# A four-layer graph network on one core: coefficient weights formed by TensorE, a feed-forward block in split products, logits in two row groups, new orders

### What does this kernel compute?

```python
x = _layernorm(x + gat(x))      # layer 0
x = _layernorm(x + gnn_1(x))    # layer 1: deg * (x Wi + b) + adj (x Wj)
x = _layernorm(x + attn(x))     # layer 2: 8 heads of 32, masked softmax
x = _layernorm(x + gnn_3(x))    # layer 3: as layer 1

# gat: four heads, then an output layer of the same form, then a feed-forward block
Wh = einsum('bnf,hfo->bhno', x, W)
f1, f2 = Wh . a[:, :O], Wh . a[:, O:]
e = leaky(f1[..., :, None] + f2[..., None, :]); e = where(adj > 0, e, NEG_INF)
head = softmax(e) @ Wh
h = concat(elu(heads)); out = elu(the same with W_out, a_out)
y = relu(out @ w1 + b1) @ w2 + b2 + out
return layernorm(y) * gamma + beta
```

### What does the change do?

1. The products W a are formed by TensorE, from transposed weights that the host passes in besides the plain ones; VectorE only copies the result out of PSUM and splits it.
2. All weights are loaded into the buffer that later holds their lower part, through two queues, and set-up is cut into small steps placed in the engines' orders; a wait for a weight stands at its first use.
3. The feed-forward block's weights, its input and its hidden layer are split: 12 split products of 256 columns for the first half; 12 of 256 and 8 of 128 columns, by an identity in float32r, for the second.
4. The output layer's logits: the coefficients are copied at columns 0 and 32, so that its two products run in two row groups, into two PSUM banks.
5. The orders of all engines and the bank rotation are new; the iteration boundary is moved, so a batch now spans five iterations on TensorE. The load of xt is released by the last read of the buffer's lower half.
6. The variance's epsilon is added by ScalarE instead of VectorE. PT3, the number of transposed attention buffers, is 5 instead of 6.

```diff
+            def s_wa():
+                pe.wait_ge(loaded_turned, 16 * N_TURNED)
+                for k in range(K):
+                    for h in range(H):
+                        at = 2 * (k * H + h)
+                        for o in range(K):
+                            ins = nc.tensor.matmul(coefficient_bank[:, at:at + 2],
+                                                   turned_heads[o][:, h * D + k * P:h * D + (k + 1) * P], a_cols[:, o, h],
+                                                   start=(o == 0), stop=(o == K - 1))
+                ins.then_inc(wa_full, 1)
...
-            def coefficient_weights(src, k, a, cols):
-
-                for half in range(2):
-                    step(nc.vector.tensor_tensor_reduce(junk[half], src, a[half], 1.0, 0.0, ALU.mult, ALU.add,
-                                                        cols[:, k, half:half + 1]), back=1)
...
             def pairs_2(b):
+
                 wait(pe, banks.was_read("f2", b))
-                wait(pe, banks.vacant("e2_", b))
-                for t in range(T):
-                    ins = nc.tensor.matmul(banks.half("e2_")[:, t], g2_query[0:2, rows_cut(t)], g2_key[0:2, :],
-                                           start=True, stop=True, tile_position=(0, 0))
-                ins.then_inc(banks.filled("e2_", b)[0], 1)
+                for t, tile in enumerate(("e2a", "e2b")):
+                    wait(pe, banks.vacant(tile, b))
+                for t, tile in enumerate(("e2a", "e2b")):
+                    at = 32 * t
+                    nc.tensor.matmul(banks.ap(tile)[:, 0:N], g2_query[at:at + 2, rows_cut(t)], g2_key[at:at + 2, :],
+                                     start=True, stop=True, tile_position=(at, 0)).then_inc(banks.filled(tile, b)[0], 1)
...
             def feed_forward_1(b):
+                if b == 0:
+                    pe.wait_ge(ff_lo, 2)
                 wait(pe, banks.was_read("av_", b))
+                pe.wait_ge(elu2_lo, b + 1)
                 wait(pe, banks.vacant("hid", b))
                 for m in range(K):
-                    for k in range(K):
-                        ins = nc.tensor.matmul(banks.half("hid")[:, m], w1_s[:, k, rows_cut(m)], out2_t[:, k],
-                                               start=(k == 0), stop=(k == K - 1))
+                    ins = product3(banks.half("hid")[:, m], parts(w1_h, w1_l, rows_cut(m)), parts(out2_h, out2_l))
                 ins.then_inc(banks.filled("hid", b)[0], 1)
 
             def feed_forward_2(b):
 
-                wait(pe, banks.was_read("hid", b))
+                if b == 0:
+                    pe.wait_ge(ff_hi, 3)
+                pe.wait_ge(hidden_lo, b + 1)
                 wait(pe, banks.vacant("y", b))
                 for t in range(T):
-                    for c in range(K):
-                        part = banks.half("y")[:, t, rows_cut(c)]
-                        for k in range(K):
-                            nc.tensor.matmul(part, hid[:, k, rows_cut(t)], w2_s[:, k, rows_cut(c)],
-                                             start=(k == 0), stop=False)
-                        ins = nc.tensor.matmul(part, out2_t[:, c, rows_cut(t)], ident[:], start=False, stop=True)
+                    product3(banks.half("y")[:, t], parts(hid_h, hid_l, rows_cut(t)), parts(w2_h, w2_l), stop=False)
+                    for part in (out2_h, out2_l):
+                        for c in range(K):
+                            ins = nc.tensor.matmul(banks.half("y")[:, t, rows_cut(c)], part[:, c, rows_cut(t)], ident_r[:],
+                                                   start=False, stop=part is out2_l and c == K - 1)
                 ins.then_inc(banks.filled("y", b)[0], 1)
...
+            def elu_lower_2(b):
+                pool.wait_ge(elu2_hi, b + 1)
+                nc.gpsimd.tensor_tensor(out2_l[:], out2_t[:], out2_h[:].bitcast(F32), ALU.subtract).then_inc(elu2_lo, 1)
...
+            def elu_upper_2(b):
+                wait(act, banks.was_read("av_", b))
+                upper(out2_h[:], out2_t[:], elu2_hi)
+
+            def hidden_upper(b):
+                wait(act, banks.was_read("hid", b))
+                upper(hid_h[:], p2[:], hidden_hi)
...
+            def hidden_lower(b):
+                dve.wait_ge(hidden_hi, b + 1)
+                nc.vector.tensor_tensor(hid_l[:], p2[:], hid_h[:].bitcast(F32), ALU.subtract).then_inc(hidden_lo, 1)
...
+            def variance(b, i):
+                if b == 0:
+                    act.wait_ge(pool_setup, 2)
+                act.wait_ge(mean_ready[i], b + 1)
+                nc.scalar.activation(var_eps[:, i], mean_var[:, i, :, 1], ACT.Identity, bias=eps[:, 0:1]).then_inc(var_ready[i], 1)
```

More of the change, by code:

```diff
@@ L187, in build @@
[L187 to L191, removed]
+        coefficient_bank = banks.bank[6]
@@ new lines, in build @@
+        loaded_wh = [sem(f"loaded_wh{part}") for part in range(2)]
+        loaded_turned, loaded_adj, loaded_out, loaded_ff, loaded_l1, loaded_qkv, loaded_l3 = (
+            sem(n) for n in ("loaded_turned", "loaded_adj", "loaded_out", "loaded_ff", "loaded_l1", "loaded_qkv", "loaded_l3"))
+        N_WH, N_TURNED, N_ADJ, N_OUT, N_FF, N_L1, N_QKV, N_L3 = 2, 3, 3, 6, 6, 3, 4, 2
+        wh_hi, wh_lo, wa_full, wa_ready = sem("wh_hi"), sem("wh_lo"), sem("wa_full"), sem("wa_ready")
+        out_hi, out_lo, wa2_full, wa2_ready = sem("out_hi"), sem("out_lo"), sem("wa2_full"), sem("wa2_ready")
@@ L213, in build @@
         stats_step = [sem(f"stats_step{i}") for i in range(5)]
+        mean_ready = [sem(f"mean_ready{i}") for i in range(5)]
         var_ready = [sem(f"var_ready{i}") for i in range(5)]
@@ L227, in on, with once @@
                 step(i - shift, *args)
-        def once(i, first, step):
+        def once(i, first, step, *args):
             if i == first:
-                step()
+                step(*args)
         def rows_of(dram, b):
@@ new lines, in load_rest @@
+            def load_rest():
+                sp.dma_start(att_mask[:].bitcast(I32), adj.rearrange("(t p) n -> p t n", p=P)).then_inc(loaded_adj, 16)
+                sp.dma_start(select[:], select_d).then_inc(loaded_adj, 16)
+                sp.dma_start(ident[:], ident_d).then_inc(loaded_adj, 16)
+                for part in range(2):
+                    ks = slice(part * KH // 2, (part + 1) * KH // 2)
+                    sp.dma_start(given["wout_l"][:, ks, 0:D],
+                                 w_out[part * H * P:(part + 1) * H * P].rearrange(tiled, p=P)).then_inc(loaded_out, 16)
+                for o in range(K):
+                    for part in range(2):
+                        sp.dma_start(turned_out[o][part], w_out_t[o * P:(o + 1) * P, part * 2 * D:(part + 1) * 2 * D])\
+                            .then_inc(loaded_out, 16)
+                sp.dma_start(columns[:], column_vectors).then_inc(loaded_ff, 16)
+                for dst, src in ((given["w1_l"], w1), (given["w2_l"], w2)):
+                    sp.dma_start(dst[:], src.rearrange(tiled, p=P)).then_inc(loaded_ff, 16)
+                sp.dma_start(rows[:], row_vectors.rearrange("(o r) n -> o r n", o=1).broadcast_to([P, 5, D])).then_inc(loaded_ff, 16)
+                for dst, src in ((l1_db, l1_b), (l3_db, l3_b)):
+                    sp.dma_start(dst[:, T - 1], src.rearrange("(o n) -> o n", o=1).broadcast_to([P, D])).then_inc(loaded_ff, 16)
@@ L262, in load_xt @@
             def load_xt(b):
-                wait(sp, (xt_lo, b))
+                for tile in ("wh00", "wh01", "wh10", "wh11", "f"):
+                    wait(sp, banks.filled(tile, b - 1))
                 sp.dma_start(xt_s[:], rows_of(xt, b)).then_inc(xt_loaded, 16)
@@ L276, in iteration, with s_qkvl @@
             def iteration(i):
[L277 to L281, removed]
+                once(i, 0, load_first)
+                on(i, 11, store)
+                on(i, 6, load_xt)
+                once(i, 6, load_rest)
+                on(i, 7, load_x)
             pipeline(iteration)
             sp.wait_ge(stored, 16 * B)
-        N_WH, N_ADJ, N_SMALL, N_2, N_3, N_4 = 2 * K, 1, 8, KH // K + 3, 6, 3
         @block.gpsimd
         def _(pool):
[L291 to L303, removed]
+            nc.gpsimd.memset(eps[:], EPS).then_inc(pool_setup, 1)
+            nc.gpsimd.memset(minus_half[:], -0.5).then_inc(pool_setup, 1)
+            pool.wait_ge(pool_setup, 2)
+            def s_qkvl():
                 for i in range(3):
[L305 to L309, removed]
+                    pool.wait_ge(qkv_hi, i + 1)
+                    nc.gpsimd.tensor_tensor(qkv_l[:, i], given["qkv_l"][:, i], qkv_h[:, i].bitcast(F32), ALU.subtract)\
+                        .then_inc(qkv_lo, 1)
             def xt_lower(b):
@@ L419, in _ @@
-            act.dma_start(columns[:], column_vectors).then_inc(loaded_small, 16)
-            act.dma_start(rows[:], row_vectors.rearrange("(o r) n -> o r n", o=1).broadcast_to([P, 5, D]))\
-                .then_inc(loaded_small, 16)
```

(129 more changed lines are left out.)

555 lines of the change are left out of this document (254 added, 301 removed), and 16 rows, old and new, of the table BANKS.

### What did one profiled run look like?

How to read it: one execution, slowest core, us unless ns; L and a number is a source line. 1 busy time by engine, 2 the same in 40 slices (tenths; PEclk the granted TensorE clock), 3 DMA queues, 4 the chain that set the end, 5 groups by cost and what they waited for, 6 DMA issues and landing times.

```text
span 1809.3 us, 41013 instructions
## 1 busy us (share of the span) xinstructions
PE 1692.5 (94%) x13440; PEld 1482.8 (82%) x13440; DVE 1450.2 (80%) x4787; ACT 1272.4 (70%) x3405; POOL 994.3 (55%) x940
## 2 busy tenths in 40 slices
PE   3489999999999999999999999999999999999985
PEld 2478888888888888888888888888888888888863
DVE  4557888888888888888888888887888888788864
ACT  3357777777777777777767777776777777677743
POOL 1346555565655556565555666555556655555643
PEclk9699999999999999999999999999999999999998
DMA  5000000000000000000000000000000000000000
GB/s 179 12 12 13 1 19 19 19 19 19 9 11 19 19 19 19 19 14 7 19 19 19 19 19 13 7 19 19 19 19 19 7 13 18 19 19 13 13 7 12
DMA packets 33055, 35.33 MB, mean 20 GB/s; under 512 B 2256, under 2 KB 32336, under 8 KB 32848
## 3 DMA queue, kind: packets, MB, share of 16 engines
q1 hardware_dynamic: 30192, 29.11, 5.2%
q10 hardware_dynamic: 2656, 3.61, 0.6%
HBM read 24.32 MB, written 8.39 MB: 18 GB/s over the span
## 4 chain that ended last, share of the span: by engine, by line
PE 87%; DVE 7%; issue 2%; POOL 1%; ACT 1%; DMA 1%; ACTq 0%; DVEq 0%; POOLq 0%
PE bank L1079 49%; PE bank L1094 14%; PE bank L1256 4%; PE bank L1191 3%; PE bank L1242 3%; PE bank L1179 3%; PE bank L1267 3%; PE bank L1117 2%; PE bank L1210 2%; PE bank L1126 2%; PE bank L1193 2%; DVE p L781 1%; DVE x L852 1%; DVE elu L829 1%; DVE x L883 1%
## 5 line engine op out<-in xcount | busy, mean ns | idle before, releaser
L323 POOL TENSOR_TENSOR p<-p,inv 128x512 f32<-128x512 f32 x416 | 431.0, 1043 | 475.9 <-DVE inv L815 475.8
L474 ACT ACTIVATE p<-p,nmax 128x256 f32<-128x256 f32 x832 | 413.8, 503 | 17.3 <-DVE nmax L781 16.1
L1094 PE MATMUL bank<-ident_s,p 128*128 128x128 f32 x1664 | 257.5, 278 | 19.5 <-issue 10.0
L1094 PEld LDWEIGHTS bank<-ident_s,p 128*128 128x128 f32 x1664 | 194.3, 141 | 61.3 <-issue 23.2
L781 DVE CUSTOM_DVE_ANT_0 p<-bank,att_mask 128x256 f32<-128x256 f32 x512 | 192.3, 417 | 38.5 <-PE bank L1094 25.7
L515 ACT ACTIVATE pt<-bank 128x512 f32<-128x512 f32 x256 | 152.6, 596 | 78.8 <-PE bank L1094 78.8
L338 POOL TENSOR_TENSOR rstd<-var_eps,minus_half 128x2 f32<-128x2 f32 x160 | 111.8, 699 | 134.1 <-DVE var_eps L847 130.7
L355 POOL TENSOR_TENSOR heads_l<-elu,heads_h 128x512 fp32r<-128x512 f32 x128 | 164.8, 1299 | 32.8 <-ACT heads_h L533 32.5
L852 DVE TENSOR_SCALAR x<-x,mean_var,rstd 128x256 f32<-128x256 f32 x320 | 158.9, 536 | 3.0 <-POOL rstd L338 2.9
L474 ACT ACTIVATION_READ_ACCUMULATOR p<-p,nmax 128x1 f32 x832 | 160.7, 193 | 0.0
L1079 PE MATMUL bank<-pt_h,feats_h 128*128 128x256 f32 x512 | 153.0, 299 | 3.7 <-DVE feats_l L748 3.3
(11 more groups left out here) (173 smaller groups left out, 5420.5 us busy)
## 6 DMA issues: line engine op xcount, KB each, us to landing
xt_s<-in_xt_dram SPq DMA_DIRECT2D x32, 256.0 KB, 2.7
x_s<-in_x_dram SPq DMA_DIRECT2D x32, 256.0 KB, 2.9
out_dram<-x SPq DMA_DIRECT2D x32, 256.0 KB, 2.1
pt<-in_w_heads_dram SPq DMA_DIRECT2D x4, 256.0 KB, 7.2
rows<-in_row_vectors_dram ACTq DMA_DIRECT2D x1, 640.0 KB, 8.4
p<-in_a_heads_dram ACTq DMA_DIRECT2D x1, 512.0 KB, 5.3
elu<-in_a_heads_dram ACTq DMA_DIRECT2D x1, 512.0 KB, 6.5
x<-in_w_out_dram SPq DMA_DIRECT2D x2, 256.0 KB, 11.6
```

The source lines that it names most:

```text
L323: nc.gpsimd.tensor_tensor(probs, probs, spread(inv), ALU.mult).then_inc(done, 1)
L474: last = nc.scalar.activation(probs[:, t], probs[:, t], ACT.Exp, bias=nmax[:, t:t + 1], scale=scale, accum_out=sums[:, t:t + 1])
L1094: ins = nc.tensor.transpose(banks.half(tile)[:, k, rows_cut(t)], src[:, t, rows_cut(k)], ident[:])
```

### What were the times without the change?

| What | Value |
|---|---|
| Time, median of 3 | 1815.33 us |
| Profiled execution, its own time | 1811.12 us |
| Its span | 1809.3 us |
| TensorE matmuls busy | 1692.5 us (94%), 13440 instructions |
| Weight loads busy | 1482.8 us (82%) |
| VectorE busy | 1450.2 us (80%) |
| ScalarE busy | 1272.4 us (70%) |
| GpSimd busy | 994.3 us (55%) |
| Chain that ended last | PE 87%, DVE 7%, issue 2%, the rest 1% or less each |

### Faster or slower?

The edit saved 3.1% of the run time.

The changed kernel takes 1756.42 us (median of 4 runs, 1753.78 to 1759.14); the kernel before 1813.4 us (median of 4 runs, 1806.9 to 1815.65). The ratio is 0.9692, 95% interval 0.9659 to 0.9724: 57 us faster. The profiled execution took 1759.14 us, its span is 1757.3 us.

The account below looks back on a forecast made before the run. The prediction took TensorE to bound the kernel. From 1815 us it subtracted 25 for TensorE's shorter products, 18 for the start and 4 net for the new orders, giving 1768 us, range 1738 to 1800.

Parts of the forecast that it names:

- TensorE bounds the kernel: Whole kernel: TensorE is busy for 94% of the span, so its time per batch, 32 times, and the start count.
- Feed-forward: Feed-forward block on TensorE: split products replace full-precision ones, changing the block by -1.0 to +0.2 us a batch.
- the open term: Second feed-forward product: eight identity products of 128 columns, a shape in no row, bounded at 59 and 217 ns each.
- Logits in two row groups: Output layer's logits: two products, listed with 1.13 us on one row group, save about 0.55 us on two.
- The start: Kernel start: TensorE's first 24.2 us without work shrink to 10 to 14, set-up waits are trimmed; about 18 us saved.
- New orders: Engines' orders: some small gaps go, and the extra split halves load engines that have slack; 4 us net saved.
- The way to slower: Feed-forward relay over four engines: TensorE waits 2 us a batch, identity products are slow; about 1850 us; slower given 0.07.

### Why was the prediction right, and where a term was wrong?

The forecast was 1768 us, range 1738 to 1800; measured were 1756.42 us. It had the right main terms (TensorE's time per batch, and the start), but its sum came so close because errors of opposite sign partly cancel: it took too much for the shorter products and far too little for the orders. The 57 us have two parts. The new orders and the new set-up are the larger one: with the feed-forward block back in full float32 and the logits back in one row group, but everything else changed, the kernel took 1777.5 us, 38 less than the kernel before on the same chip. The shorter products of TensorE give the other 19 or so. By the trace, about 15 of the 38 come from the start and 18 from the steady part and the end, where mainly the falls of TensorE's clock went (21 us before) and late stores took part of that back (12.6 us).

**TensorE bounds the kernel: right.** Undoing both savings on TensorE lengthened the undisturbed iteration (one of the steady ones in which nothing comes late, 50.94 us) by 0.79 us, as much as the two singly (0.43 for the row group, 0.37 for the feed-forward block).

**Feed-forward, -1.0 to +0.2 us a batch: right.** The first product went from 1.73 to 1.49 us, the second from 2.60 to 2.37. The eight identity products, the open term, take 98 ns each, within the bounds of 59 and 217. With the block alone back in full float32 the undisturbed iteration was 0.37 us longer, which makes 10 us, and the whole kernel took 1762.65 us, 6 more than the changed one, with overlapping intervals. In that trace the ramp (up to the fourth batch) and the end (from the last batch on) were 9.5 us shorter, but TensorE's idle time in them was the same within 1 us and its clock higher, so this is not a price of the split steps that the runs show.

**Logits in two row groups, 0.55 us a batch: nearly right.** The distance of starts fell by 0.48 us, from 1.11 to 0.63; with one row group put back alone the iteration was 0.43 us longer and the kernel took 1766.63 us. The Trainium skill, "TensorE: Matmul & The Clock Gate", section "Why this matters for your kernels", says that products with few rows run at the same time when they lie in different row groups; the trace agrees, by these two distances.

The forecast took 25 us for both; by the variant without them the two are worth 57 - 38 = 19 us. This term was somewhat too large.

**The start, 18 us: right in size, wrong in its parts.** The ramp is 16.3 us shorter and the end 1 us longer. The forecast let TensorE begin at 10 to 14 us, and it did begin at 12.0; but the first batch's first product began at 20.1, against 24.2, because the sixteen full-precision products of 2 columns, called tiny in the forecast, take 7.0 us. They ran at the pace of the low clock: 0.43 us from start to start, where the same form takes 0.22 in a stretch at the full clock. Most of the 16 us came later: TensorE no longer idles 10 us for the set-up of the output weights ahead of its place. No run puts the old set-up back, so this share is read from the traces and not tested by itself.

**New orders, 4 us net: this term was mis-sized.** The forecast saw small gaps only. Three things were in it.

First, the clock: before, TensorE's granted clock fell to half in 13 of 28 steady iterations, each time behind 2.8 to 3.3 us of thin products (contractions over 2 rows, then 32 weight columns), and this made those iterations 1.6 us longer, 21 us in all. After, with dense products between the two kinds of logit products, it fell once, behind a wait of 1.89 us for a late store. With nothing but one group of six dense products moved in between in the kernel before, the falls went away altogether, though the idle times of TensorE stayed (20.7 and 13.5 us). That one line saved 5 us net (1811.0 us against 1815.8), since the groups around it took 0.49 us more in each iteration: the 21 us are what the falls cost, not what any cure for them brings. The Trainium skill, same page, section "HAM oscillation — how this bites in real kernels", puts the falls of the clock inside a kernel down to TensorE waiting, without work, between its groups of matmuls. For the 13 falls here the trace disagrees: in ten of them TensorE was listed busy without a break before the fall, and in the others for all but 0.15 us at most. For the one fall after the change it agrees in kind, with the wait of 1.89 us.

Second, idle time: TensorE's waits for normalised rows and sums went from 0.79 to 0.50 us in an undisturbed iteration, which is nearly all of the 0.33 us by which the undisturbed iteration shortened without the shorter products, 9 us in 28.

Third, some of it was given back: seven stores landed 3.7 to 4.4 us after issue instead of 2.1, and the new order put a step that waits for the store ahead of one that TensorE needs, 1.8 us each time, 12.6 us in all. With that step moved back by three places those waits were gone, and the kernel took 1751.2 us.

With the shorter products undone, the trace is 33.6 us shorter than before (1775.7 against 1809.3), of which the ramp has 15.3; so the orders' share is 18 us, not 4.

**The way to slower, 2 us of waiting in the feed-forward relay in each batch:** it did not come. In the steady part TensorE waited at the first feed-forward product in seven iterations, and the cause was the store, not the relay. In the ramp and the end it waited 3.5 us in all for halves that the relay makes.

What stays open: what exactly in a run of thin products makes the clock fall, why before it fell in about every second iteration and not in each, and why after only one of seven waits for a store had a fall behind it. A run with the thin products put together again in the changed kernel (1873.3 us, a fall in each iteration) also brought 1.9 us of new waits per iteration between them, and can't tell that.

### What carries over to other kernels?

Where one engine is busy nearly all the time, cut the trace at a step that each iteration has and compare iterations of the same work: two lengths in turn (52.1 and 53.6 us here) point to something that is not in any instruction count, and the granted clock of each window tells whether it is the clock. Thin products that follow each other can cost more than their own time, so try dense ones between them, and look afterwards at what the move itself adds. A step that waits for a store should stand behind those that the bounding engine waits for, since here some stores took twice as long as the others.

### What did the runs show of the hardware?

- In the kernel before, the granted clock fell to 1.2 GHz behind 3.2 us of thin products with no listed idle time; products of 512 columns then started 0.43 us apart instead of 0.23. In the changed kernel it fell once, behind 1.89 us of waiting between dense products.
- Products of 128 columns in the split type, with the identity as moving operand, start 98 ns apart; products of 256 columns 118 ns. Here half the columns is not half the time.
- Full-precision products of 2 columns start 0.22 us apart with the granted clock on record as full, with weight loads listed at 192 ns each; at the start of the kernel, before the first record of the clock, the same form takes 0.43 us, with loads of 333 ns.
- Stores of 256 KB landed 2.1 us after issue, but in the changed kernel seven of 32 took 3.7 to 4.4 us, in the kernel before one of 32 (3.38 us).
